# Score products of a transformer layer in 64x64 tiles of TensorE, in ten joint units a row

### What is the reference?

```python
q, k, v = split(x @ w_qkv)                      # 32 rows, 16 heads, 256 positions, 8 wide
theta = pos * INV_FREQ * exp(log_scale)[head]
q, k = rotate(q, theta), rotate(k, theta)
scores = where(causal, q @ k.T / sqrt(8), -inf) # 256 x 256 for each head
attn = softmax(scores) @ v
x = layernorm(x + attn @ w_o)
x = layernorm(x + mx(x) @ mx(weight).T + bias)  # mx: blocks of 32, fp6 e2m3 grid
```

### Which lines change?

A head takes 64 rows of the array (48 terms, and two rows for the maximum in the turned product), and the two heads of a pair lie in rows 0 to 63 and 64 to 127. A matmul uses a 64x64 tile: row group s for the head, column half c for the pairs 4c to 4c + 3. One unit fills a bank with 64 queries (or keys) of pairs in the lower partitions and the same of other pairs in the upper ones. There are ten units of either product in a row, and unit k of both is issued together: the scores of row b + 2 in row group k % 2, the turned scores of row b in the other. Keys keep their natural order. The stacks have four buffers, the maxima go to the stacks in 8 transfers instead of 4, rows of ones are set in GpSimd's fill of k_st instead of by six VectorE additions, and the scales are spread over partitions by a matmul at the start. The row loop is written out in all engines; exponentials of units 0 and 1 have three buffers. In the diff below the removed bodies of score_unit, t_block, t_mask and t_unit, shown above, are left out.

```diff
-HROWS = TERMS * DH
-SROWS = 2 * HROWS
-TROWS = SROWS + 4
+SROWS = TERMS * DH
+TROWS = SROWS + 2
 FB = 32
 NFB = D // FB
 FP6_MAX = 7.5
-U = 3
+R = 3
+W = 4
...
-S_UNITS = 12
-X_COLS = ((0, 0), (1, 256), (3, 448))
+UNITS = 10
...
+def unit_of(k):
+
+    return (0, 0) if k < 2 else (1 + (k - 2) // 2 % 2, (k - 2) // 4)
+
+
+def score_pieces(k):
+
+    kind, g = unit_of(k)
+    if kind == 0:
+        return [(a, 1, 128 * a, 128) for a in range(4)]
+    if kind == 1:
+        return [(2 * g + j, 3, 256 * j, 256) for j in range(2)]
+    return [piece for j in range(2) for piece in ((2 * g + j, 2, 256 * j, 192), (2 * g + j, 0, 256 * j + 192, 64))]
+
+
+def turned_pieces(k):
+
+    kind, g = unit_of(k)
+    if kind == 0:
+        return [(a, 2, 128 * a, 128) for a in range(4)]
+    if kind == 1:
+        return [(2 * g + j, 0, 256 * j, 256) for j in range(2)]
+    return [piece for j in range(2) for piece in ((2 * g + j, 1, 256 * j + 64, 192), (2 * g + j, 3, 256 * j, 64))]
...
-        q_st = sb("q_st", [128, U, PAIRS, N], BF16)
-        k_st = sb("k_st", [128, U, PAIRS, 2, KB, NKB], BF16)
+        q_st = sb("q_st", [128, W, PAIRS, N], BF16)
+        k_st = sb("k_st", [128, W, PAIRS, N], BF16)
...
         def slots(eng, slot):
 
-            first = U + LAG
-            steps = (B - LEAD - first) // U
-            for b in range(-LEAD, first):
-                slot(Row(0, b))
-            with eng.Fori(0, steps) as i:
-                for u in range(U):
-                    slot(Row(i, first + u))
-            for b in range(first + U * steps, B + LAG):
-                slot(Row(0, b))
+            for b in range(-LEAD, B + LAG):
+                slot(Row(b))
...
-                    sp.wait_ge(max_ready, max_value)
-                    for k in range(4):
-                        row = q_st[SROWS + k:SROWS + k + 1, n.r, :, :].rearrange("p a (t n) -> p (a t) n", t=TILES)
-                        sp.dma_start(row, nmax_t[16 * k:16 * k + 16, n.r, :]).then_inc(s_mrow[n.r], 16)
+                    sp.wait_ge(max_ready, n.count(1, 1))
+                    for part in range(2):
+                        for s in range(2):
+                            p, first = 64 * s + SROWS + part, 32 * part + 16 * s
+                            for c in range(2):
+                                sp.dma_start(q_st[p:p + 1, n.w, 4 * c:4 * c + 4, :].rearrange("p a (b q) -> p (a b) q", b=NKB),
+                                             nmax_t[first:first + 16, n.r, KB * c:KB * c + KB]
+                                             ).then_inc(s_mrow[n.r], 16)
                 n = b + 3
                 if n.here:
-                    sp.wait_ge(s_scr[n.r], written)
-                    if n.after(U):
-                        sp.wait_ge(t_made, t_old)
+                    sp.wait_ge(s_scr[n.r], n.turn(32, 32))
+                    if n.after(W):
+                        sp.wait_ge(t_made, n.count(UNITS, UNITS - UNITS * W))
 
                     stacks = scratch[n.r].rearrange("t (o s h a) n -> (t o) s h a n", o=2, s=2, a=PAIRS)
                     for s in range(2):
-                        rows = slice(HROWS * s, HROWS * s + HROWS)
-                        sp.dma_start(q_st[rows, n.r, :, :].rearrange("p a n -> p (a n)"),
+                        rows = slice(64 * s, 64 * s + SROWS)
+                        sp.dma_start(q_st[rows, n.w, :, :].rearrange("p a n -> p (a n)"),
                                      stacks[0:2 * TERMS, s].rearrange("t h a n -> t h (a n)")
                                      ).then_inc(s_stk[n.r], 16)
-                        sp.dma_start(k_st[rows, n.r, :, s, :, :].rearrange("p a j b -> p a (j b)"),
+                        sp.dma_start(k_st[rows, n.w, :, :].rearrange("p a n -> p (a n)"),
...
+            def eye(s):
+
+                return ident_b[64 * s:64 * s + 64, 64 * s:64 * s + 64]
+
+            def score_piece(n, k, i, c):
+
+                s, bank = k % 2, ps_s[(UNITS * n.c + k) % len(ps_s)]
+                a, b, col, w = score_pieces(k)[i]
+                rows = slice(64 * s, 64 * s + SROWS)
+                nc.tensor.matmul(bank[64 * c:64 * c + 64, col:col + w], q_st[rows, n.w, 4 * c + a, KB * b:KB * b + KB],
+                                 k_st[rows, n.w, 4 * c + a, 0:w], start=(i == 0), stop=True,
+                                 tile_position=(64 * s, 64 * c), skip_group_check=True)
+
+            def score_mask(n, k, c):
+
+                s, bank, kind = k % 2, ps_s[(UNITS * n.c + k) % len(ps_s)], unit_of(k)[0]
+                o, m = bank[64 * c:64 * c + 64, :], mask_s[64 * s:64 * s + 64, :]
+                if kind == 0:
+                    o, m = o.rearrange("q (a k) -> q a k", a=4)[:, :, KB:2 * KB], m.unsqueeze(1).broadcast_to([64, 4, KB])
+                elif kind == 1:
+                    o, m = o.rearrange("q (a k) -> q a k", a=2)[:, :, 3 * KB:], m.unsqueeze(1).broadcast_to([64, 2, KB])
+                else:
...
+                    o = o.rearrange("q (a b k) -> q a b k", a=2, k=KB)[:, :, 2:4, :]
+                    m = m.unsqueeze(1).unsqueeze(1).broadcast_to([64, 2, 2, KB])
+                return nc.tensor.matmul(o, eye(s), m, start=False, stop=True, tile_position=(64 * s, 64 * c),
+                                        skip_group_check=True)
+
+            def turned_piece(n, k, i, c):
+
+                s, bank = (k + 1) % 2, ps_t[k % len(ps_t)]
+                a, b, col, w = turned_pieces(k)[i]
+                rows = slice(64 * s, 64 * s + TROWS)
+                nc.tensor.matmul(bank[64 * c:64 * c + 64, col:col + w], k_st[rows, n.w, 4 * c + a, KB * b:KB * b + KB],
+                                 q_st[rows, n.w, 4 * c + a, KB * b:N], start=(i == 0), stop=True,
+                                 tile_position=(64 * s, 64 * c), skip_group_check=True)
+
+            def turned_mask(n, k, c):
+
+                s, bank, kind = (k + 1) % 2, ps_t[k % len(ps_t)], unit_of(k)[0]
+                o, m = bank[64 * c:64 * c + 64, :], mask_t[64 * s:64 * s + 64, :]
+                if kind == 0:
+                    o, m = o.rearrange("k (a q) -> k a q", a=4)[:, :, 0:KB], m.unsqueeze(1).broadcast_to([64, 4, KB])
+                elif kind == 1:
+                    o, m = o.rearrange("k (a q) -> k a q", a=2)[:, :, 0:KB], m.unsqueeze(1).broadcast_to([64, 2, KB])
+                else:
...
+                    o = o.rearrange("k (a b q) -> k a b q", a=2, q=KB)[:, :, 0:2, :]
+                    m = m.unsqueeze(1).unsqueeze(1).broadcast_to([64, 2, 2, KB])
+                return nc.tensor.matmul(o, eye(s), m, start=False, stop=True, tile_position=(64 * s, 64 * c),
+                                        skip_group_check=True)
+
+            def units(ns, nt, *ks):
+
+
+                for k in ks:
+                    if ns.here:
+                        if ns.after(1) or k >= len(ps_s):
+                            pe.wait_ge(s_used, ns.count(UNITS, k + 1 - len(ps_s)))
+                        if k == 0:
+                            if ns.c == 0:
+                                pe.wait_ge(consts_ready, 1)
+                                nc.tensor.transpose(ps_o[:, 0:128], xd[:, 0, :], ident).then_inc(wf_turned, 1)
+                            arrived(pe, s_stk, ns, 4)
+                    if nt.here:
+                        if nt.after(1) or k >= len(ps_t):
+                            pe.wait_ge(probs_ready, nt.count(UNITS, k + 1 - len(ps_t)))
+                        if k == 0:
+                            arrived(pe, s_mrow, nt, 8)
+                    for i in range(len(score_pieces(k))):
+                        for c in range(2):
+                            if ns.here:
+                                score_piece(ns, k, i, c)
+                        for c in range(2):
+                            if nt.here:
+                                turned_piece(nt, k, i, c)
+                    if ns.here:
+                        score_mask(ns, k, 0)
+                        score_mask(ns, k, 1).then_inc(s_made, 1)
+                    if nt.here:
+                        turned_mask(nt, k, 0)
+                        turned_mask(nt, k, 1).then_inc(t_made, 1)
...
-                S(b + 1, 10)
-                T(b, 1)
-                S(b + 1, 11)
+                units(b + 2, b, 0)
...
-            for s in range(2):
-                for r in range(U):
-                    v = k_st[SROWS:TROWS, r, :, s, :, :].rearrange("p a j b -> p a (j b)")
-                    m = ts(v, v, cst[SROWS:TROWS, C_SEL + s:C_SEL + s + 1], None, ALU.add, ALU.bypass)
...
-                cols = nmax[:, n.r, :].rearrange("q (s a t) -> q a s t", s=2, t=TILES)
+                cols = nmax[:, n.r, :].rearrange("q (s a b) -> q s a b", s=2, b=NKB)
                 for k in ks:
-                    dve.wait_ge(s_made, n.count(S_UNITS, k + 1))
-                    p = 2 * (k // 3)
-                    bank = ps_s[k % len(ps_s)][:, :]
-                    if k % 3 == 2:
```

(128 more changed lines are left out.)

213 lines of the change are left out of this document (82 added, 131 removed).

### What does the profiler show before the change?

One profiled execution on the slowest core, in us unless ns is written; L12 is line 12 of the kernel. 1 busy time (PEld: TensorE's weight loads), 2 busy tenths in 40 slices (PEclk: granted clock), 3 DMA queues, 4 the chain that ended last, 5 costly groups with the idle time before them and its releaser, 6 DMA issues. The chain is left out here.

```text
span 594.3 us, 17801 instructions
## 1 busy us (share of the span) xinstructions
PE 495.9 (83%) x5793; PEld 368.5 (62%) x5793; DVE 499.3 (84%) x1239; ACT 405.4 (68%) x878; POOL 347.1 (58%) x360
## 2 busy tenths in 40 slices
PE   2238688999889989999999899999989989889972
PEld 1114466676667667767766667666667767667751
DVE  5857458898789999999999999999999989888753
ACT  3324566776568778777777787777887787666752
POOL 8455343665555666666666666666666666542353
PEclk9999789998789999999999999999999999889985
DMA  2176665454565565566656666665565566553000
GB/s 64 45 180 140 143 145 127 106 122 112 127 153 125 136 146 124 138 136 135 139 141 148 151 151 151 140 146 137 128 131 137 136 135 139 129 126 87 27 19 18
DMA packets 115597, 73.12 MB, mean 123 GB/s; under 512 B 9440, under 2 KB 108256, under 8 KB 115552
## 3 DMA queue, kind: packets, MB, share of 16 engines
q1 hardware_dynamic: 115552, 72.55, 53.0%
HBM read 34.24 MB, written 29.36 MB: 107 GB/s over the span
## 5 line engine op out<-in xcount | busy, mean ns | idle before, releaser
L602 ACT ACTIVATE probs<-ps_t 128x512 f32<-128x512 f32 x320 | 183.1, 594 | 68.0 <-PE ps_t L407 65.2
L841 DVE TENSOR_REDUCE nmax<-ps_s 128x2 f32<-128x512 f32 x256 | 171.8, 681 | 45.9 <-PE ps_s L394 43.1
L382 PE MATMUL ps_s<-k_st,q_st 96*128 96x512 bf16 x256 | 101.5, 397 | 53.1 <-DMA k_st<-scratch 53.0
L399 PE MATMUL ps_t<-q_st,k_st 100*128 100x128 bf16 (+3 forms) x1024 | 128.2, 238 | 0.5 <-DMA q_st<-nmax_t 0.5
L399 PEld LDWEIGHTS ps_t<-q_st,k_st 100*128 100x128 bf16 x1024 | 106.4, 116 | 34.0 <-issue 4.1
L394 PE MATMUL ps_s<-mask_s,ident_b 128*128 128x256 bf16 (+1 forms) x384 | 123.1, 321 | 0.0
L838 DVE TENSOR_REDUCE nmax<-ps_s 128x4 f32<-128x512 f32 x128 | 87.4, 683 | 5.6 <-PE ps_s L394 4.5
L407 PE MATMUL ps_t<-mask_t,ident_b 128*128 128x128 bf16 (+2 forms) x576 | 83.2, 217 | 0.0
L441 PE MATMUL ps_v<-probs,v_st 128*32 128x256 f32 (+3 forms) x2048 | 82.8, 302 | 0.0
L977 POOL TENSOR_TENSOR rot<-qk_b,sin_t 128x512 f32<-128x512 f32 x32 | 41.5, 1296 | 69.7 <-DMA qk_b<-qk_a 69.7
L441 PEld LDWEIGHTS ps_v<-probs,v_st 128*32 128x32 f32 x2048 | 57.3, 109 | 35.0 <-issue 17.5
(11 more groups left out here) (94 smaller groups left out, 934.9 us busy)
## 6 DMA issues: line engine op xcount, KB each, us to landing
scratch<-parts SPq DMA_DIRECT2D x64, 384.0 KB, 5.2
q_st<-scratch SPq DMA_DIRECT2D x64, 192.0 KB
k_st<-scratch SPq DMA_DIRECT2D x64, 192.0 KB
qk_b<-qk_a SPq DMA_DIRECT2D x64, 128.0 KB, 4.1
x_in<-in_L_attn_x SPq DMA_DIRECT2D x32, 128.0 KB, 4.5
x_res<-in_L_attn_x SPq DMA_DIRECT2D x32, 128.0 KB, 4.3
out<-y_out SPq DMA_DIRECT2D x32, 128.0 KB, 3.3
q_st<-nmax_t SPq DMA_DIRECT2D x128, 4.0 KB, 1.8
```

Source lines behind the costliest of these rows:

```text
L382: nc.tensor.matmul(bank[:, :], q_st[0:SROWS, n.r, p, 128:256], k_st[0:SROWS, n.r, p, :, :, :].rearrange("p s j b -> p (s j b)"), start=Tru ...
L399: nc.tensor.matmul(bank[:, col:col + N - KB * blk], k_st[0:TROWS, n.r, p, :, :, blk].rearrange("p s j -> p (s j)"), q_st[0:TROWS, n.r, p, ...
L602: nc.scalar.activation(probs[:, k, :], ps_t[(10 * n.c + k) % len(ps_t)][:, :], ACT.Exp, scale=1.0 / math.sqrt(DH)).then_inc(probs_ready, 1)
L841: nc.vector.tensor_reduce(cols[:, p + k % 3, :, 1], bank.rearrange("q (s k) -> q s k", s=2), AX.X, ALU.max, negate=True).then_inc(s_used, 1)
```

### How long did it take before?

| | us |
|---|---|
| time, median of three runs | 591.21 (587.06 to 601.98) |
| span of the profiled execution | 594.3 |
| PE busy / its weight loads | 495.9 (83%) / 368.5 (62%) |
| VectorE busy | 499.3 (84%) |
| ScalarE busy | 405.4 (68%) |
| GpSimd busy | 347.1 (58%) |
| DMA queue 1 | 53.0% of 16 engines' span |
| mean granted clock of TensorE | 0.956 of full speed |

### What was predicted before the run?

PE and VectorE were taken to bound each row, with VectorE setting the new slot at 15.0 us. From 591 us, 29 us for the rows and 7 us for setup were taken off: 555 us, range 532 to 584.

### What happened to the run time?

The edit cost 36.7% of the run time.

The changed kernel takes 807.38 us (median of four runs, 806.31 to 809.44) against 589.48 us: a ratio of 1.367, 95% interval 1.360 to 1.374. The ratio is taken from fast runs alone and so differs a little from that of the two medians.

The account below looks back on a forecast made before the run.

Parts of the forecast that it names:

- Two engines limit a row of the kernel before: Steady part: in a slot of 15.93 us PE is busy 14.64 us and VectorE 15.21 us, so these two limit it.
- The wait for k_st goes: PE's row: the 1.23 us idle for the DMA filling k_st disappears, since four stack buffers free the load.
- PE needs at most about 13.8 us of a slot: PE's row: 168 small matmuls at 38 ns cost 6.4 us, replacing 22 units of some 7.3 us.
- The rival by which the small tiles stream one by one: PE: 168 matmuls take 11.9 us, slot 19.3 us, about 700 us total; slower by over 2% had chance 0.13.
- VectorE's maxima: VectorE's row: 12 reductions become 10 units, less 1.36 us; four splits add about 0.15 us each; 15.21 becomes about 14.45.
- VectorE then sets the slot: Steady part: the slot becomes 15.0 us with some waiting left, 0.9 us less on 32 rows, or 29 us.
- Setup: less 7 us: Before the first scores: six VectorE additions into k_st, 7.67 us, go, saving 7 us.
- The mild rival: Joint units: score and turned units wait for each other's bank; slot near 15.9 us, time near 585 us; no separate chance.
- Instruction loading of the written-out loop: Row loop: written-out rows make instruction loading visible; slot near 15.9 us, time near 585 us; no separate chance.

### Why was the prediction wrong?

The forecast was 555 us, range 532 to 584. The kernel took 807 us.

**Main cause.** The change closed a ring through SyncE's DMA queue that is longer than any engine's work. In the changed kernel the first joint unit of a slot holds the scores of row b + 2, which need the stacks of that row, and the turned scores of row b. In it and behind it stands everything that the next stack load waits for: the exponential after which ScalarE makes the last copy of the split, and the transposed maxima. The next load is therefore issued only after this row's stacks have landed: 6.2 us to the copy, 1.3 to issue the scratch write, 8.0 to issue eight transfers of maxima, 3.3 to issue the loads, 4.4 until they land, 23.5 us in all with the gaps, where the slot of the kernel before took 15.9. PE stood idle 9.5 us in it. Links taken away shorten the time, though PE has the same 8675 matmuls: with four transfers instead of eight 734 us, with the copy moved early 713 us, with the copy early and the joint unit behind two other products 649 us, with the copy early and no maxima sent after the fourth row 589 us, within 1% of the kernel before.

**Step by step.**

- *Two engines limit a row of the kernel before (PE busy 14.64 us, VectorE 15.21 of 15.93).* True of the busy times, but not all that set the slot. The same slot is also the sum of a ring: 8.47 us from the first score unit to the issue of the loads, 3.35 to issue them, 4.11 until they land. In such a kernel less work on an engine shortens the row only as far as it shortens the ring.
- *"The wait for k_st goes, since with four stack buffers the load no longer waits for the row just being turned."* This is the step that failed. The buffer wait did go (in the kernel before SyncE waited 81.5 us in all for the turned units of the old row, in the changed one not at all); but a transfer starts when its last condition holds, and the others, the copy and whatever stands ahead in the issuing queue, had moved behind the data that the load one row earlier brings. PE's wait for these loads grew from 53 to 297 us.
- *The eight transfers in place of four* were part of the diff and not in the sum at all. In the slot they took 8.0 us of SyncE's issuing, against 3.4 us for four before.
- *PE needs at most about 13.8 us of a slot, 6.4 us of it for 168 small matmuls.* Right as a bound, with one slip that changes nothing: 12 score units at 0.33 us and 10 turned ones at 0.31 are 7.1 us, not 7.3. Twelve matmuls of a joint unit passed in 0.40 us at full clock (404.67 to 405.07), 33 ns each, under the 38 ns assumed; with the ring opened (copy early, no maxima sent after the fourth row) PE was busy 11.6 us of a slot. The Trainium skill (TensorEngine Tiling (Array Packing), "Key Properties") says that tiles run independently and in parallel; the trace agrees, as the twelve streams have 2560 columns, which one after the other, at the 0.22 us that 512 columns took in the kernel before, would need 1.1 us. The rival by which the small tiles stream one by one, 700 us, is nearest to the measured time, but by luck: in the changed kernel its mechanism did not occur.
- *VectorE's maxima: 1.36 us less, 0.6 us more for the split reductions.* Right: the reductions fell from 259.2 to 235.4 us, 0.74 us a row.
- *VectorE then sets the slot, at 15.0 us.* Not reached even with the ring opened in that way (15.8 us): other waits took its place, the scratch write ahead of the loads among them, and VectorE still filled 15.0 us of the slot read. PE's relief, 11.6 us busy instead of 14.6, bought nothing here.
- *Setup: less 7 us, as the additions into k_st go.* Too large. The first score matmul came at 38.6 us instead of 41.9, and in both kernels it waited for the DMA that loads the stacks.
- *The mild rival, joint units that wait for each other's bank, near 585 us*, had the right suspicion, that joining two units joins their waits, but asked only about banks. The wait that mattered was the one for the stacks.
- *Instruction loading of the written-out loop* was named as a mild risk. Written out alone, the kernel before took 2.3% longer (1.7 to 2.9), 13 us; a small part of 218.

**What stays open.** With the two products' units issued apart again in the old order the kernel took 813 us (819 with four transfers), with the turned units lagged by two 752 (743 with four), though PE hardly waited for the stacks any more (7 to 13 us in all). These kernels are held by other exchanges between PE, ScalarE and VectorE, with TensorE at half clock for much of the slot. How much of this is the clock and how much the order was not separated; so that small tiles cost time where the two products don't share the array is not excluded. What the clock costs in the changed kernel's own ring was read from a trace only: the attention-value group and the v product at its head take 3.34 us; in the kernel before, at full clock, the same two took 1.84 us (313.99 to 315.83). The difference of 1.5 us over 31 slots is an estimate of some 47 of the 218 us. Four buffers alone in the kernel before, where the loads stood ready to be issued 2.6 us earlier, were not run.

### What carries over to other kernels?

Before joining two streams of work in one unit, write down for each what it waits for and what waits for it: the joint unit waits for both, and holds up everything behind both. Where a load's issue depends, through any engine's program order or a DMA queue's order, on the work that used the load before, the links add up to a floor for the period, whatever the engines' busy shares say. Count the issue time of small transfers ahead of a large one as a link of that floor, and add buffers only after asking which condition of the load comes last.

### What did the runs show of the hardware?

- Issuing eight transfers of 2 KB from SyncE took 8.01 us right behind the scratch write and 5.64 us when it came 8 us after the start of the write's issue: the same instructions, 1.0 and 0.7 us each. Why was not tested.
- TensorE's granted clock was 0.50 for the first 4.4 us after a wait of 9.7 us, as the rows above show. It was also 0.50 in stretches where PE was busy without a gap, 4.20 of 4.20 us and 4.30 of 4.30 us, in the run with small tiles issued one product after the other (mean clock 0.683 at 80% busy); just ahead of them PE had idled for 0.84 of 2.30 us and 1.48 of 2.90 us. The kernel before had 1.00 from 300 to 400 us at 91% busy. PE's busy share alone did not tell the clock. The Trainium skill (TensorE: Matmul & The Clock Gate, "What's actually happening") says that the half rate is the default and activity releases it; the first case agrees with that, and no run here shows what in the second case withheld it.
- In the run with the copy early and no maxima sent after the fourth row the clock was 1.00 in the slot read, with PE busy 11.62 of 15.82 us in joint tiles. In the slot behind it, after PE had been idle for 2.15 us, it was 0.68 from 422 to 423 us and 0.50 from 423 to 425 us; over the whole run its mean was 0.915.
